# A two-layer graph kernel: ten instead of four gather tiles a layer fetched row by row, by two queues, and small work moved to other places

### What is the reference?

```python
def _rgcn_conv(x, src, dst, edge_type, edge_weight, W, root, bias):
    xj = x[src]
    m = jnp.zeros((xj.shape[0], W.shape[2]), dtype=x.dtype)
    for r in range(W.shape[0]):
        mask = (edge_type == r).astype(x.dtype)[:, None]
        m = m + mask * (xj @ W[r])
    m = m * edge_weight[:, None]
    out = jax.ops.segment_sum(m, dst, num_segments=x.shape[0])
    return out + x @ root + bias

ew = (edge_weight - edge_weight.min()) / (edge_weight.max() - edge_weight.min() + 1e-08)
h = jnp.maximum(_layernorm(x, axis=-1), 0.0)
h = jax.nn.relu(_rgcn_conv(h, src, dst, edge_type, ew, W1, root1, b1))
h = _rgcn_conv(h, src, dst, edge_type, ew, W2, root2, b2)
return x + h                      # x: 3125 x 128 float32
```

### What was edited?

Six tiles of each layer (the last of slot 0 in laps 4, 8, 12, 16, 20 and 24) are fetched by SyncE, 32 rows a lap, and four more (the one before, in laps 8, 13, 18 and 24) by ScalarE, 24 rows a lap, each issued between two activations. VectorE multiplies the row numbers by 512 once, and a fetch takes a register's value as a byte offset. The test of the edges' regularity and the addition of a bias to the node's own rows, which VectorE did in one go in the first layer's lap 1, are spread over the laps, one step a lap; ScalarE and VectorE do some of the first work in another order, and the first group of lap 2 gets its index earlier. TensorE does 24 transposes into an unused area near the end of each layer and 24 and 12 more at the beginning of the second. Some loads of parameters move behind the first gathers.

```diff
-ROWWISE_LAPS = (5, 10, 15, 20)
-ROWWISE_PER_LAP = 26
+FILL = 24
+ROWWISE_LAPS = (4, 8, 12, 16, 20, 24)
+ROWWISE_PER_LAP = 32
+ACT_ROW_LAPS = (8, 13, 18, 24)
+ACT_ROWS_FROM = 2
+ROW_BYTES = F * 4
...
+        row_bytes = [table.bitcast(mybir.dt.uint8).rearrange("n f -> (n f)") for table in rows]
...
+        def fetch_row(eng, l, start, table, buffer, p, done):
+
+            row = row_bytes[l][ds(start, ROW_BYTES)].rearrange("(o f) -> o f", o=1)
+            eng.dma_start(table[p:p + 1, buffer, :].bitcast(mybir.dt.uint8), row).then_inc(done, 16)
...
             def gather_rowwise(l, first, count):
...
-                    sp.dma_start(rowwise_rows[p:p + 1, rowwise_buffer(l, i), :], rows[l][ds(values.pop(0), 1), :]
-                                 ).then_inc(rowwise_gathered[l][i], 16)
+                        values = row_starts(mybir.EngineType.SP, rowwise_index, i, p, run)
+                    fetch_row(sp, l, values.pop(0), rowwise_rows, rowwise_buffer(l, i), p, rowwise_gathered[l][i])
...
-                for k in range(GROUP - by_matmul(l, lap, s) - rowwise(l, lap, s)):
-                    gather_tile(l, s, k, rows_gathered[l][s])
+                for k in range(GROUP - by_matmul(l, lap, s)):
+                    if not (k == GROUP - 1 and rowwise(l, lap, s) or k == GROUP - 2 and row_by_act(l, lap, s)):
+                        gather_tile(l, s, k, rows_gathered[l][s])
...
+            def fetch_rows(l, lap, count):
+
+                for _ in range(count if lap >= ACT_ROWS_FROM and fetched[l] < P * len(ACT_ROW_LAPS) else 0):
+                    i, p = fetched[l] // P, fetched[l] % P
+                    if p == 0 and i >= 2:
+
+                        act.wait_ge(windows_summed[l], ACT_ROW_LAPS[i - 2] * SLOTS + 1)
+                    elif p == 0 and l == 1:
+                        act.wait_ge(windows_summed[0], ACT_ROW_LAPS[i - 2 + len(ACT_ROW_LAPS)] * SLOTS + 1)
+                    if not starts:
+                        starts.extend(row_starts(mybir.EngineType.Activation, act_row_index, i, p, INDEX_RUN))
+                    fetch_row(act, l, starts.pop(0), act_rows, i % 2, p, act_rows_fetched[l][i])
+                    fetched[l] += 1
+
             def build_select(l, g, s, tiles):
 
                 for k in tiles:
                     last = nc.scalar.activation(select[:, s, k, :], numbers[:, 0:COLS], ACT.Abs,
                                                 bias=key[:, ds(g * GROUP + k, 1)], scale=-1.0)
+                    fetch_rows(l, g // SLOTS, k >= 2)
...
                     last = nc.scalar.activation(select[:, s, k, :], select[:, s, k, :], ACT.Relu,
                                                 bias=weight[:, ds(g * GROUP + k, 1)],
                                                 scale=minus_weight[:, ds(g * GROUP + k, 1)])
+                    fetch_rows(l, g // SLOTS, 1)
...
                         renew_select(0, SLOTS + s, s)
+                        if s == SLOTS - 2:
+
+                            act.wait_ge(windows_summed[0], SLOTS + 1)
+                            place_index(0, 2 * SLOTS, 0)
...
+            def bias_own_rows(b):
+
+                nc.vector.tensor_tensor(x_sb[:, b * F:(b + 1) * F], x_sb[:, b * F:(b + 1) * F], b_sb[1][:, :], ALU.add
+                                        ).then_inc(x_biased, 1)
...
+            for index in (rowwise_index, act_row_index):
+                nc.vector.tensor_scalar(index[:, :], index[:, :], float(ROW_BYTES), None, ALU.mult
+                                        ).then_inc(row_starts_ready, 1)
...
+                    if l == 0:
+                        edge_regularity(lap)
+                        if lap == 2:
+                            dve.wait_ge(params_loaded, 96)
+                        for b in range(LAPS - 3, BLOCKS) if lap == LAPS - 1 else (lap - 2,) if lap >= 2 else ():
+                            bias_own_rows(b)
...
-                    if l == 0 and is_static(lap) and lap == 1:
-                        edge_regularity()
-                        dve.wait_ge(params_loaded, 96)
-                        own = x_sb[:, :].rearrange("p (b f) -> p b f", f=F)
-                        nc.vector.tensor_tensor(own, own, b_sb[1][:, None, :].to_broadcast([P, BLOCKS, F]), ALU.add
-                                                ).then_inc(x_biased, 1)
-                        dve.wait_ge(x_biased, 1)
...
+            def fill_in(count):
+
+                for _ in range(count):
+                    nc.tensor.transpose(idle_ps, identity[:, :], identity[:, :])
...
                     sum_group(l, lap * SLOTS + 2, 2, lap)
+                    if last:
+                        staged(l, fin, b - 1)
+                        fill_in(FILL)
...
                 if matmul_lap(l, 0):
+                    if l == 1:
+                        staged(0, regular_finish[0], LAST - 2)
+                        fill_in(FILL)
                     spread_sources(l, 0)
+                    if l == 1:
+                        fill_in(FILL // 2)
```

More of the change, by code:

```diff
@@ L54, with gnn_kernel @@
 PARTS = 2
+FILL = 24
 TAIL = N_EDGES // P
 RAW_GROUPS = SLOTS
-ROWWISE_LAPS = (5, 10, 15, 20)
-ROWWISE_PER_LAP = 26
+ROWWISE_LAPS = (4, 8, 12, 16, 20, 24)
[3 more added lines that the diff above has]
+ROW_BYTES = F * 4
 INDEX_RUN = 16
-FIRST_SPLITS = {2: (0,), 3: (1,), 4: (2,), 5: (3, 4)}
+FIRST_SPLITS = {1: (0,), 2: (1,), 3: (2,), 4: (3,), 5: (4,)}
 FIRST_CONSTANTS = P + BLOCKS + TILES - TAIL + COLS
 CONSTANTS = FIRST_CONSTANTS - COLS + BCOLS + TILES
-def gnn_kernel(nc, x_rows, x_blocks, src, rowwise_src, dst, window_base, edge_type, edge_weight, constants,
+def gnn_kernel(nc, x_rows, x_blocks, src, rowwise_src, act_row_src, dst, window_base, edge_type, edge_weight, constants,
                W1, root1, b1, W2, root2, b2, out_rows):
@@ L139, in gnn_kernel @@
         rowwise_rows = sb("rowwise_rows", [P, 2, F])
+        act_row_index = sb("act_row_index", [len(ACT_ROW_LAPS), P], i32)
+        act_rows = sb("act_rows", [P, 2, F])
+        row_bytes = [table.bitcast(mybir.dt.uint8).rearrange("n f -> (n f)") for table in rows]
         select = sb("select", [P, SLOTS, GROUP, COLS])
@@ L155, in gnn_kernel @@
         sources_ps = other_block_ps
+        idle_ps = block_ps[:, F:2 * F]
         x_loaded = [sem(f"x_loaded{c}") for c in range(CHUNKS)]
@@ L177, in gnn_kernel @@
         rowwise_indexed = sem("rowwise_indexed")
+        row_starts_ready = sem("row_starts_ready")
+        act_rows_fetched = [[sem(f"act_rows_fetched{l}_{i}") for i in range(len(ACT_ROW_LAPS))] for l in range(2)]
         rowwise_gathered = [[sem(f"rowwise_gathered{l}_{i}") for i in range(len(ROWWISE_LAPS))] for l in range(2)]
@@ L279, in rowwise, with row_by_act, row_starts @@
             return s == 0 and lap in ROWWISE_LAPS
+        def row_by_act(l, lap, s):
+            return s == 0 and lap in ACT_ROW_LAPS
         def rowwise_so_far(lap):
-            return sum(before <= lap for before in ROWWISE_LAPS)
+            return sum(before <= lap for before in ROWWISE_LAPS + ACT_ROW_LAPS)
+        def fetch_row(eng, l, start, table, buffer, p, done):
+            row = row_bytes[l][ds(start, ROW_BYTES)].rearrange("(o f) -> o f", o=1)
+            eng.dma_start(table[p:p + 1, buffer, :].bitcast(mybir.dt.uint8), row).then_inc(done, 16)
+        def row_starts(engine, index, i, p, run):
+            _, loaded = nc.values_load_multi_w_load_instructions(
+                index[i:i + 1, p:p + run], engines=[engine], min_val=0, max_val=(N_NODES - 1) * ROW_BYTES,
+                skip_runtime_bounds_check_because="the row of a source node, an index of the gathers as well")
+            return list(loaded)
         def rowwise_buffer(l, i):
@@ L301, in _ @@
             sp.dma_start(base_sb[:, :], window_base).then_inc(edges_loaded, 16)
+            sp.dma_start(rowwise_index[:, :], rowwise_src).then_inc(rowwise_indexed, 16)
+            sp.dma_start(act_row_index[:, :], act_row_src).then_inc(rowwise_indexed, 16)
             for c in range(CHUNKS):
@@ L306, in _ @@
                              ).then_inc(rows_stored, 16)
+            sp.wait_ge(raw_gathered[RAW_GROUPS - 1], 16 * GROUP)
             for l, (w, root, b) in enumerate(((W1, root1, b1), (W2, root2, b2))):
@@ L311, in _ @@
             sp.dma_start(constants_sb[:, FIRST_CONSTANTS:], constants[:, FIRST_CONSTANTS:]).then_inc(last_constants_loaded, 16)
-            sp.dma_start(rowwise_index[:, :], rowwise_src).then_inc(rowwise_indexed, 16)
             def gather_rowwise(l, first, count):
@@ L357, in store @@
                 sp.wait_ge(fin["stored"], 16 * BLOCKS)
-            sp.wait_ge(rowwise_indexed, 16)
+            sp.wait_ge(row_starts_ready, 2)
             sp.wait_ge(rows_stored, 16 * CHUNKS)
@@ L451, in raw_rows @@
                 for k in range(GROUP):
-                    if k == GROUP - 1 and g + 1 < RAW_GROUPS:
+                    if k == GROUP - 1 and g + 2 < RAW_GROUPS:
                         raw_std(g + 1)
@@ L470, in place_cols @@
```

(61 more changed lines are left out.)

### What does the profiler show before the change?

One profiled execution on the slowest core, in us unless ns is written; L12 is line 12 of the kernel. 1 busy time (PEld: TensorE's weight loads), 2 busy tenths in 40 slices (PEclk: granted clock), 3 DMA queues, 4 the chain that ended last, 5 costly groups with the idle time before them and its releaser, 6 DMA issues.

```text
span 830.6 us, 20637 instructions
## 1 busy us (share of the span) xinstructions
PE 720.6 (87%) x5757; PEld 692.0 (83%) x5757; DVE 668.8 (81%) x999; ACT 590.0 (71%) x1923; POOL 608.2 (73%) x643
## 2 busy tenths in 40 slices
PE   0377999999999999999878989998998998989885
PEld 0276999999999989999768989888898988989884
DVE  7678888898888888888348888888888888888871
ACT  8784877787777777777467777776776777667670
POOL 7766777777777777777737777777777777777773
PEclk9987999999999999999869999999999999999996
DMA  7412222223223222322222222222222222222221
GB/s 241 117 47 54 71 81 76 68 76 84 69 71 86 71 72 76 97 69 69 72 57 57 55 60 59 56 63 57 59 62 56 59 60 59 59 58 60 58 55 45
DMA packets 48092, 58.66 MB, mean 71 GB/s; under 512 B 12726, under 2 KB 36772, under 8 KB 47972
## 3 DMA queue, kind: packets, MB, share of 16 engines
q0 software_dynamic: 20352, 41.72, 19.2%
q1 hardware_dynamic: 27476, 15.34, 6.3%
q10 hardware_dynamic: 144, 0.20, 0.1%
HBM read 46.08 MB, written 4.84 MB: 61 GB/s over the span
## 4 chain that ended last, share of the span: by engine, by line
POOL 38%; issue 26%; PE 22%; DVE 7%; DMA 3%; DVEq 2%; ACT 1%; POOLq 0%; ACTq 0%
POOL gathered L381 37%; PE gather_ps L948 7%; PE window_ps L907 6%; PE edge_ps L948 5%; DVE source_onehot L681 4%; DMA gathered<-rows,slot_index 2%; POOL h_rows L376 2%; PE block_ps L1003 1%; DVEq L652 1%; PE other_block_ps L963 1%; DVE sums L663 1%; DMA h_rows<-x_rows,src_sb 1%; PE block_ps L983 1%; PE block_ps L981 0%; DVE gathered L692 0%
## 5 line engine op out<-in xcount | busy, mean ns | idle before, releaser
L381 POOL DMA_INDIRECT gathered<-rows,slot_index x620 | 589.7, 951 | 206.4 <-issue 182.1
L681 DVE TENSOR_TENSOR source_onehot<-other_block_ps,constants_sb 128x1664 fp32r<-128x1664 f32 (+1 forms) x276 | 497.6, 1817 | 32.1 <-PE edge_ps L948 21.3
L482 ACT ACTIVATE select<-select,weight,minus_weight 128x96 f32<-128x96 f32 x766 | 295.5, 456 | 23.2 <-ACT select L475 0.4
L948 PE MATMUL gather_ps<-parts,source_onehot 128*128 128x256 f32 x2300 | 304.9, 285 | 0.3 <-DVE source_onehot L681 0.3
L948 PEld LDWEIGHTS gather_ps<-parts,source_onehot 128*128 128x128 f32 x2300 | 280.2, 189 | 0.7 <-DVE source_onehot L681 0.7
L907 PE MATMUL window_ps<-select,gathered 128*128 128x96 f32 x1516 | 206.6, 280 | 54.1 <-DMA gathered<-rows,slot_index 37.4
L907 PEld LDWEIGHTS window_ps<-select,gathered 128*128 128x128 f32 x1516 | 188.8, 195 | 68.0 <-issue 43.5
L475 ACT ACTIVATE select<-constants_sb,key 128x96 f32<-128x96 f32 x766 | 224.2, 363 | 0.0
L663 DVE TENSOR_TENSOR sums<-sums,window_ps 128x96 f32 x392 | 98.2, 251 | 82.6 <-PE window_ps L907 47.9
L948 PE MATMUL edge_ps<-parts,source_onehot 128*128 128x256 f32 x1150 | 154.1, 289 | 8.2 <-DVE parts L700 4.9
L460 ACT COPY slot_index<-src_sb 128x4 int32<-128x4 int32 x192 | 36.5, 193 | 166.7 <-PE window_ps L907 162.4
(11 more groups left out here) (88 smaller groups left out, 203.2 us busy)
## 6 DMA issues: line engine op xcount, KB each, us to landing
rowwise_rows<-rows SPq DMA_DIRECT2D x1024, 0.5 KB
gathered<-rows,slot_index POOLq DMA_INDIRECT x620, 2.5
sums<-zeros SPq DMA_DIRECT2D x24, 256.0 KB
x_sb<-x_blocks SPq DMA_DIRECT2D x5, 320.0 KB, 6.0
rows<-h_rows SPq DMA_DIRECT2D x5, 320.0 KB, 3.0
rows<-h_rows SPq DMA_DIRECT2D x24, 64.0 KB
out_rows<-h_rows SPq DMA_DIRECT2D x24, 64.0 KB
W_sb<-W SPq DMA_DIRECT2D x2, 256.0 KB, 4.0
```

The costliest lines, as they stand in the source:

```text
L381: nc.gpsimd.indirect_dma_start(out=gathered[:, s, k, :], out_offset=None, in_=rows[l], in_offset=bass.IndirectOffsetOnAxis(ap=slot_index[: ...
L482: last = nc.scalar.activation(select[:, s, k, :], select[:, s, k, :], ACT.Relu, bias=weight[:, ds(g * GROUP + k, 1)], scale=minus_weight[: ...
L681: nc.vector.tensor_tensor(source_onehot[:, blocks, :], sources_ps[:, None, k * P:(k + 1) * P].to_broadcast([P, count, P]), node_id[:, bloc ...
L948: last = nc.tensor.matmul(gather_ps[q // len(HALVES)][:, 0:PARTS * F], source_onehot[:, b, :], parts[l][:, b, :, :].rearrange("p q f -> p ...
```

### What were the times without the change?

| what | value |
|---|---|
| time, median of 3 runs | 831.49 us (828.98 to 832.1) |
| the profiled execution | 832.51 us, its span 830.6 us |
| busy, share of the span | TensorE 87%, VectorE 81%, GpSimd 73%, ScalarE 71% |
| chain that ended last | GpSimd 38%, issue 26%, TensorE 22%, VectorE 7%, DMA 3% |
| GpSimd's indirect gathers (L381) | 620, 589.7 us busy, 206.4 us idle before them |
| small transfers of rows from SyncE | 1024 of 0.5 KB |

### What happened to the run time?

New time over old: 0.9757, so faster.

The changed kernel takes 810.17 us (median of 4 runs, 809.4 to 813.41) against 831.41 us: ratio 0.9757, 95% interval 0.9724 to 0.979, so 21 us faster. The span of the profiled execution went from 830.6 to 807.6 us.

A forecast was written before the change was run, and what follows sets the result against it. The prediction took GpSimd to bound the kernel where the change acts: 831.5 - 14.9 - 5 - 2 = 809.6 us. It predicted 810 us, range 796 to 838; faster 0.74, the same 0.07, slower 0.19.

The forecast's parts named there:

- 12 gathers fewer: GpSimd, both layers: ten instead of four tiles of each layer taken from it, 12 gathers at 1.245 us, 14.9 us gained.
- Early laps: First laps: VectorE's 3.48 us bias addition split into 25 small ones, index and selects placed earlier; 5 us gained.
- The turn: Between the layers, where GpSimd waits 11.92 us and TensorE's granted clock is 0.61: filler transposes may give 2 us.
- SyncE's price: SyncE's queue: 32 rows a lap at an estimated 0.42 us a row, 13.4 us a lap, which fits.
- ScalarE's price: ScalarE: 24 fetches of 0.41 us, 9.7 us against 4.0 us waiting a lap, fit only if mostly under activations.
- The strongest counter-case: Only half of ScalarE's fetching hides, 4.9 us against 4.0 us room; about 43 laps lengthen by 0.9 us: about 849 us.

### Why was the prediction right?

The main cause of the 21 us is that GpSimd's queue bounds the kernel and was given 12 gathers less. With the 12 gathers put back and all else kept as changed the kernel took 825.1 us, 14.9 us more than the changed kernel's 810.17 us; with only ScalarE's eight tiles put back 820.47 us, 10.3 us more. That is 1.24 and 1.29 us a gather, and the distance between two gathers in the trace is 1.249 us. The other changes together gave the remaining 6.4 us, where the prediction had 7.

- **12 gathers fewer, 14.9 us.** Right, and it could be read from one row: count of gathers, the time between their starts, and that nearly all of the idle time between them was GpSimd's own issue. TensorE's 87% of busy time, higher than GpSimd's 73%, was no objection. Busy time leaves out the issue between two gathers, 0.30 us of each 1.249 us.
- **Early laps, 5 us.** The size was right: GpSimd's delay in the first layer, what its gathers' starts lie further apart than 1.249 us, shrank by 4.4 us. I expected this from breaking VectorE's long bias addition apart and from placing indices and selects earlier; the first cause was wrong, so the size is in part luck. With the test and the addition back in one go the time was 810.94 us, the same: the long addition holds one gather for 3.24 us, but the steps spread over the laps make each of about five laps 16.7 us instead of 15.06 us long, and GpSimd waits for indices there (5.6 us from 100 to 200 us, against 2.1 us with the steps in one go). The delay after 100 us grew from 0.4 to 4.9 us as that before 100 us fell from 9.8 to 0.9 us. With test and addition in one go the delay was 6.0 us, against 5.7 us in the changed kernel and 10.1 us in the kernel before, so nearly all of the 4.4 us came with the other early work; placing one group's index earlier was worth about 2 us of GpSimd's delay in a trace, and no run tells where the rest came from.
- **The turn, 2 us.** From the last gather of one layer to the first of the next it was 12.87 us and is 10.18 us, 2.7 us less. The cause was right, the filler transposes and TensorE's clock, but the 2 us hold only for the gap as it was: with the filler and the old gathers it was 10.66 us, 2.2 us less. Without the filler, the changed kernel's gap was 15.26 us, so there the filler is worth 5.1 us. In the kernel before it was already TensorE's slow chain that set the end of the gap, and not the last gather: TensorE stood idle for 2.66 us, fell to a granted clock of 0.50 and needed 21.6 us from the gather that it had waited for to the next layer. Without the filler that chain took 21.5 us in the changed kernel as well, and as two of the 12 gathers saved lie beside it, 2.4 us of the main gain would have been lost there. The prediction priced the gap before, and not what it would become.
- **SyncE's price.** I estimated 0.42 us a row, 13.4 us a lap, and it was 0.37 us, 11.7 us. That the byte offsets are what lets 32 rows fit was right: with SyncE's fetches by row number again, a row cost 0.47 us, SyncE ran out of time (8.8 us of waiting for finished blocks in place of 63.8 us), TensorE waited 64 us for rows, and the kernel took 876.28 us, 66 us more than the changed one and 45 us more than the kernel before.
- **ScalarE's price.** The strongest counter-case, about 849 us (its terms add up to 848), let half of each fetch show on ScalarE, 4.9 us a lap against 4.0 us of room. It did not come. Taking the fetches out gave ScalarE back 83 us of waiting, 0.08 us a fetch and about 1.9 us in each of some 43 laps: the 0.23 us of an issue lie under the activation that runs, and what shows is nearly all the loading of the starts (77.2 us). GpSimd's waits for indices are 17.2 us in the changed kernel and were 12.3 us before.

Along GpSimd's gathers the profiled span of 830.6 us lost 15.0 us by fewer gathers, 4.4 us by less delay in the first layer, 2.7 us at the turn, and 0.9 us at the start and the end: 23.0 us, to 807.6 us. The medians of the measured times differ by 21 us. The Trainium skill, in "DMA: Bandwidth & Descriptors", section "Issuing engines are not separate DMA queues", says that starting transfers from several engines saves only the sequencer's time of starting them, usually small beside the transfer. The first half agrees: all of the main gain is time of issue, 1.249 us of GpSimd's for a gather. Small it is not here: a gather takes 2.6 us from issue to landing by the page after, and GpSimd issues 608 of them nearly without a pause.

### What carries over to other kernels?

When one queue only issues transfers at a fixed distance, count its issues: each one moved to a queue with room gives its distance, whatever the shares of busy time say. Price the receiving queue by the lap: time a row times rows, plus what it does already, against the lap's length; there a saved instruction per transfer (0.47 to 0.37 us) can decide between a gain of 21 us and a loss of 45 us. Before breaking a long side job into steps, look whether the laps that take the steps have room on that engine: laps that took a step of some 0.56 us with a wait behind it were 1.5 to 1.7 us longer here. And where a gain lies in a gap between two stages, ask what will set the end of that gap after the other changes.

### What did the runs show of the hardware?

- 1024 transfers issued from ScalarE's queue between activations cost ScalarE 83 us, 0.08 us each, though an issue takes 0.23 us. Loading 16 register values at once does stop ScalarE: at two loads the waits put down to issue were 0.80 us (at 502 us of the changed kernel) and 1.47 us (at 512 us), and 77.2 us of such waits over 64 loads make 1.2 us each, an estimate that puts all of them down to the loads.
- One vector addition over 3200 columns held a gather of GpSimd's for 3.83 us (3.24 us in the run that put it back), where a gather takes 0.94 us; the gather ended 0.82 us after the addition. With 25 additions of 128 columns in its place only 7 of 608 gathers took 0.98 us or more, the longest 1.50 us. The Trainium skill, in "SBUF — State Buffer", section "SBUF: two separate sides", says that VectorE and GpSimd share a pair of ports, and that a VectorE operation with two inputs in SBUF, or a GpSimd operation that reads SBUF, holds the pair for the whole instruction if it starts first, while the other is fully blocked. The long gather agrees with that; no run here tells ports from another cause.
- Without the filler TensorE stood idle for 2.41 us until 399.23 us; its granted clock was 1.00 (2.4 GHz) before, 0.50 (1.2 GHz) from 400 to 412 us, though it was busy all that time, and eight products took 1.97 us. With 24 transposes that compute nothing in that idle time the clock was 1.00 up to 408 us, and the eight products took 1.08 us.
- In the changed kernel 24 transposes took 2.78 us at a granted clock of 1.00, and 24 others of the same shape, after 3.61 us in which TensorE stood idle, 5.33 us, with the clock at 0.50 from 410 to 416 us.
